# A folded layer norm: centring moved into Wq, the deviation into the exponential's scale, and finer first loads

## The chip, the cores and the metric

The kernel runs on one core of a Trainium2 chip, in one launch. The metric is the device time of one execution in microseconds (us), the median over several runs; lower is better. The engines are TensorE (PE in the profile, with its weight loads as PEld), VectorE (DVE), ScalarE (ACT), GpSimd (POOL) and SyncE (SP), which here only issues DMAs. Each engine works through its own list of instructions in order; they meet at semaphores.

## The reference

One layer of a gated cross-attention model: `x` is (4, 256, 128), the context `ctx` is (4, 1601, 128), everything is fp32.

```python
def layernorm(x): return (x - mean(x)) / sqrt(var(x) + 1e-5)

def xattn(query, key):                       # one head of 128
    Q = query @ Wq.T; K = key @ Wk.T; V = key @ Wv.T
    return softmax(Q @ K.T) @ V

def ffn(h):                                  # mixture of experts
    scores = sigmoid(h @ w_gate.T)           # 16 experts in 4 groups
    # the best 2 groups by the sum of their top 2, then the best 4 experts of those;
    # their scores, normed to a sum of one, are the combine weights
    routed = sum_e combine[e] * ((silu(h @ w1[e].T) * (h @ w3[e].T)) @ w2[e].T)
    shared = (silu(h @ w1s.T) * (h @ w3s.T)) @ w2s.T
    return routed + shared

x = x + tanh(g_xattn) * xattn(layernorm(x), ctx)
x = x + tanh(g_ffn)   * ffn(layernorm(x))
```

## The kernel before

The 1024 queries are 8 tiles of 128, two for each of the 4 batches; tile s belongs to batch s // 2. For each batch the context comes twice: transposed (`cT`, 128 features by 1601 keys, in two buffers), for the scores, and natural (`cN`), for the weighted sum. Wq and Wk are multiplied into one matrix `wqk`, so the scores of a tile are `(xn @ wqk) @ ctx.T` with no keys projected.

**Splits.** The score products run as three fast fp32r products of a high and a low part (`q_hi`, `q_lo`, `cT_hi`, `cT_lo`). ScalarE makes each high part (`cT_high`, L427; `q_high`, L440). The low part is a subtraction: by VectorE for the queries (`q_low`, L618) and for batch 0 (`cT_low0`, L624), by GpSimd for batches 1 to 3 (`cT_low`, L371).

**A tile's attention.** The keys of a tile stand in four PSUM banks of about 400, taken as three chunks: banks 0 and 1, bank 2, bank 3. PE fills a chunk (`score`, L912). VectorE reduces it to its maximum (`chunk_maximum`, L634) and after the third takes the negated maximum of the tile (`maximum`, L640). Then ScalarE writes exp(score - max) with its row sum, chunk by chunk (`exponential`, L445). PE turns the probabilities in pairs of 128 keys (`turn`), ScalarE or VectorE moves them out of PSUM, and PE weighs `cN` with them (`weigh`). From batch 2 on, the rest of an earlier batch is interleaved: `attend`, `residual`, the second norm (`norm_y`), turned and split, and the router's logits.

**Start.** SP loads x of batch 0, then the three chunks of the first `cT`, with x of batch 1 between them, then `cT` of batch 1, the rest of x, and `cN`, weights, `cT` of batch 2 and so on. ScalarE's queue loads Wq and Wk. VectorE first writes the router's constants, takes mean and variance of x (`x_stats`, L607), waits for GpSimd's power -1/2 (`rsqrt`, L363), and writes the normed rows `xn` (`norm_x`, L611). PE turns them (`turn_x`), ScalarE moves them to `xnT`, and PE multiplies by `wqk` (`query`). Until then PE runs products of the identity that nobody reads (`warm`; `WARM` says how many at each of three places). `sel_raw`, a constant for the router, is written by GpSimd into the buffer of `xn` once x has been turned.

**What sets the order.** Everything is written out by hand: the block of each engine is its program. GpSimd's order matters below: `cT_low(2)` in three chunks, a fill and two selects for `sel_raw`, `w_low(0)` (which waits for VectorE's `w_high(0)`), `cT_low(3)` with a power between its chunks, `w_low(1)`, `w_low(2)`. On VectorE `attention_scale(b - 2)` (L656) stands between the second and third chunk maximum of tiles 4 and 6.

After the attention come the router and 18 steps of expert products (two halves of the tokens, eight pairs of experts and the shared one each).

## Time and profile before

| | |
|---|---|
| runs | 124.2, 124.47, 124.88 us; median 124.47 |
| span of the profiled execution | 123.1 us |
| the median less that span | 1.4 us |
| PE busy | 112.3 us, 91% |
| PE weight loads | 94.7 us, 77% |
| VectorE busy | 92.9 us, 75% |
| ScalarE busy | 65.7 us, 53% |
| GpSimd busy | 50.2 us, 41% |
| chain that ended last | PE 37%, VectorE 33%, DMA 11%, issue 7%, ScalarE 7%, GpSimd 2% |
| granted TensorE clock | full in all 40 slices |
| DMA | 9.71 MB, nearly all in the first 26 us |

The profiled execution has no time of its own beside its span; the 1.4 us that the median is longer than the span lie around it. All times below are counted from the start of the span. "Busy" is not "bound": PE at 91% is often working on something that could as well be done later, and what ends a wait is read from the chain and from the bracket behind a row, which gives the idle time of the engine ahead of the instruction and who ended it.

### The profile page before, as it was taken

The page shows a single profiled execution, that of the slowest core. Times are in us where ns is not written, and L with a number is a line of the kernel's source. Part 1 is how long each engine was busy: PE and PEld are TensorE (multiplying, and loading weights), DVE is VectorE, ACT ScalarE, POOL GpSimd, SP SyncE. Part 2 cuts the span into 40 slices and gives each one's busy share as a digit, 9 for nine tenths or more (in the row PEclk, how much of TensorE's full clock was granted, in tenths as well). Part 3 has the DMA queues.
Part 4 walks back from the last instruction along what each step waited for, and adds up shares of the span by engine and source line. Part 5 has one row for each costly group of instructions (what it writes and reads, how often), then busy time and mean ns, then how long its engine had stood idle before and what let it go on. Part 6 is the DMA issues. An engine that isn't in the chain of part 4 may idle for free.

```text
span 123.1 us, 1927 instructions
## 1 busy us (share of the span) xinstructions
PE 112.3 (91%) x584; PEld 94.7 (77%) x584; DVE 92.9 (75%) x259; ACT 65.7 (53%) x144; POOL 50.2 (41%) x45
## 2 busy tenths in 40 slices
PE   5989989979969999999999998969998969999990
PEld 5879968949959889798988887848875748888860
DVE  2678878808998639896799994898999958766442
ACT  4255997476359182747583335328954265644500
POOL 2241903199934806230250230182453547566400
PEclk9999999999999999999999999999999999999999
DMA  3997699950033000000000000000000000020002
GB/s 105 334 367 235 258 413 426 409 204 7 0 66 134 0 0 0 0 0 0 5 0 0 0 3 0 0 0 0 5 0 0 0 0 3 0 88 3 5 0 85
DMA packets 4067, 9.71 MB, mean 79 GB/s; under 512 B 852, under 2 KB 2520, under 8 KB 4056
## 3 DMA queue, kind: packets, MB, share of 16 engines
q1 hardware_dynamic: 3768, 9.45, 20.7%
q10 hardware_dynamic: 288, 0.13, 0.4%
q8 instruction: 5, 0.08, 0.2%
q14 instruction: 6, 0.05, 0.1%
HBM read 9.06 MB, written 0.52 MB: 78 GB/s over the span
## 4 chain that ended last, share of the span: by engine, by line
PE 37%; DVE 33%; DMA 11%; issue 7%; ACT 7%; POOL 2%; DVEq 1%; ACTq 0%
DMA cT<-in_ctxT 9%; PE ps_x L962 6%; PE ps_s L892 5%; PE ps_s L894 5%; PE ps_s L893 5%; DVE attn_scale L663 4%; DVE chunk_max L637 3%; PE ps_x L946 3%; DVE y L683 3%; DVE stats L599 2%; PE ps_x L1041 2%; DMA x_sb<-in_x 2%; PE ps_x L1062 2%; POOL rstd L366 2%; PE ps_x L1064 2%
## 5 line engine op out<-in xcount | busy, mean ns | idle before, releaser
L962 PE MATMUL ps_x<-pT,cN 128*128 128x256 f32 (+1 forms) x104 | 26.9, 381 | 0.2
L416 POOL TENSOR_TENSOR z_lo<-probs,z_hi 128x512 fp32r<-128x512 f32 x11 | 14.2, 1293 | 13.9 <-ACT z_hi L515 13.9
L962 PEld LDWEIGHTS ps_x<-pT,cN 128*128 128x128 f32 (+1 forms) x104 | 17.7, 190 | 2.0 <-issue 0.7
L452 ACT ACTIVATE probs<-ps_s,neg_max 128x800 f32<-128x800 f32 (+2 forms) x21 | 14.6, 705 | 4.1 <-DVE neg_max L643 3.9
L946 PE MATMUL ps_x<-ident,probs 128*128 128x128 f32 (+1 forms) x104 | 16.0, 274 | 0.5 <-ACT probs L452 0.5
L637 DVE TENSOR_REDUCE chunk_max<-ps_s 128x1 f32<-128x800 f32 (+2 forms) x21 | 14.3, 708 | 2.6 <-PE ps_s L894 2.4
L790 DVE TENSOR_TENSOR probs<-probs,ps_s 128x512 f32<-128x512 f32 (+1 forms) x17 | 11.0, 654 | 6.6 <-PE ps_s L894 4.7
L366 POOL TENSOR_TENSOR rstd<-vareps,neghalf 128x2 f32<-128x2 f32 (+1 forms) x7 | 6.3, 900 | 23.3 <-DVE vareps L605 23.3
L464 ACT COPY pT<-ps_x 128x512 f32<-128x512 f32 x16 | 9.4, 586 | 11.2 <-PE ps_x L946 11.1
L509 ACT ACTIVATE probs<-ps_s 128x512 f32<-128x512 f32 (+1 forms) x19 | 10.9, 579 | 8.3 <-PE ps_s L894 8.1
L892 PE MATMUL ps_s<-yT_hi,w_hi 128*128 128x512 f32 x36 | 14.8, 412 | 0.5 <-DVE probs L790 0.5
L376 POOL TENSOR_TENSOR cT_lo<-cT,cT_hi 128x800 fp32r<-128x800 f32 (+2 forms) x9 | 10.5, 1191 | 11.2 <-ACT cT_hi L432 7.3
L946 PEld LDWEIGHTS ps_x<-ident,probs 128*128 128x128 f32 (+1 forms) x104 | 12.7, 140 | 3.0 <-ACT probs L452 0.8
L894 PE MATMUL ps_s<-yT_hi,w_lo 128*128 128x512 f32 x36 | 14.2, 393 | 0.0
L893 PE MATMUL ps_s<-yT_lo,w_hi 128*128 128x512 f32 x36 | 14.0, 390 | 0.0
L892 PE MATMUL ps_s<-cT_hi,q_hi 128*128 128x400 f32 (+1 forms) x28 | 11.5, 410 | 1.0 <-ACT probs L452 0.9
L381 POOL TENSOR_TENSOR w_lo<-w_raw,w_hi 128x1152 fp32r<-128x1152 f32 x3 | 7.9, 2641 | 10.7 <-DVE w_hi L632 10.7
L894 PE MATMUL ps_s<-cT_hi,q_lo 128*128 128x400 f32 (+1 forms) x28 | 9.7, 346 | 0.0
L893 PE MATMUL ps_s<-cT_lo,q_hi 128*128 128x400 f32 (+1 forms) x28 | 9.6, 345 | 0.0
L432 ACT CAST cT_hi<-cT 128x800 fp32r<-128x800 f32 (+2 forms) x12 | 7.0, 641 | 4.6 <-DMA cT<-in_ctxT 4.6
L515 ACT CAST z_hi<-probs 128x512 fp32r<-128x512 f32 x11 | 6.8, 620 | 4.2 <-DVE probs L800 4.2
L416 POOL TENSOR_TENSOR z_lo<-cT,z_hi 128x512 fp32r<-128x512 f32 x5 | 6.6, 1319 | 6.0 <-ACT z_hi L515 6.0
(128 smaller groups left out, 228.3 us busy)
## 6 DMA issues: line engine op xcount, KB each, us to landing
cN<-in_ctxN SPq DMA_DIRECT2D x4, 768.0 KB
cT<-in_ctxT SPq DMA_DIRECT2D x3, 800.5 KB, 11.0
w_raw<-in_w1T SPq DMA_DIRECT2D x1, 576.0 KB, 11.1
w_raw<-in_w3T SPq DMA_DIRECT2D x1, 576.0 KB, 12.0
w_raw<-in_w2T SPq DMA_DIRECT2D x1, 576.0 KB, 3.6
out_T<-xnT SPq DMA_DIRECT2D x4, 128.0 KB, 1.8
cT<-in_ctxT SPq DMA_DIRECT2D x1, 400.0 KB, 3.9
x_sb<-in_x SPq DMA_DIRECT2D x2, 128.0 KB, 3.0
```

Source lines behind the costliest of these rows:

```text
L376: nc.gpsimd.tensor_tensor(cT_lo[:, b % 2, a:e], cT[:, b % 2, a:e], cT_hi[:, b % 2, a:e].bitcast(F32), ALU.subtract).then_inc(s_cTlo, 1)
L416: nc.gpsimd.tensor_tensor(z_lo[:, k, :], z[i % Z_RING], z_hi[:, k, :].bitcast(F32), ALU.subtract).then_inc(s_zlo, 1)
L452: nc.scalar.activation(probs[:, b % 2, qt, a:e].rearrange("p (k w) -> p k w", k=banks), chunk_scores(s, c), ACT.Exp, bias=neg_max[:, s:s + 1],
L464: nc.scalar.copy(pT[0:r, g % PT_RING, 0:w], ps_t[0:r, g % 2, 0:w]).then_inc(s_pT["act"], 1)
L509: nc.scalar.activation(silu[i % 2][:, m], h1[i % 2][:, m], ACT.Silu).then_inc(s_silu, 1)
L637: nc.vector.tensor_reduce(chunk_max[:, s, c:c + 1], chunk_scores(s, c), AX.XY, ALU.max).then_inc(s_cmax, 1)
L790: nc.vector.tensor_tensor(gated[i % 2][:, m], silu[i % 2][:, m], h3[i % 2][:, m], ALU.mult).then_inc(s_gated, 1)
L892: nc.tensor.matmul(out, lh, rh, start=True, stop=False)
L893: nc.tensor.matmul(out, lh, rl, start=False, stop=False)
L894: return nc.tensor.matmul(out, ll, rh, start=False, stop=True)
L946: ins = nc.tensor.transpose(ps_t[0:rows(t), g % 2, o:o + P], probs[:, b % 2, qt, t * P:t * P + rows(t)], ident[:, :])
L962: ins = nc.tensor.matmul(ps_o[:, 0:SEQ], cN[0:r, b, t * D:(t + 1) * D], pT[0:r, g % PT_RING, n * SEQ:(n + 1) * SEQ], start=(t == 0), stop= ...
```

## The change

The first layer norm is no longer computed on x. Its mean is removed by centring the rows of Wq: since the mean of x is subtracted along the same axis that Wq contracts, `(x - mean) @ Wq.T` equals `x @ (Wq - row mean).T`. Its reciprocal deviation is one number for a query, so it multiplies the whole row of scores, and is given to the exponential as its scale.

- **Removed:** `norm_x` of all three groups (8 VectorE instructions) and the wait of PE's transposes for it. `turn_x` now takes `x_sb` as it lands.
- **Added:** `center_wq` on VectorE, a row sum and a fused multiply-add of 128 columns. The product of Wq and Wk waits for it.
- **Maximum:** for each of the 8 tiles a second VectorE instruction of one column. The negated maximum goes to `raw_max` and is multiplied by `rstd` into `neg_max`, with a semaphore wait between the two.
- **Exponential:** 24 instructions get `scale=rstd[:, s:s + 1]`, a value for each partition, where there was the constant 1.
- **First keys:** batch 0's `cT` is loaded, cast and subtracted bank by bank (4 DMAs, 4 casts, 4 subtractions of 400 columns) where it was done chunk by chunk (3 of each, the first of 800). Wk is loaded by SP's queue, between x of batch 0 and the first bank, and no longer by ScalarE's.
- **Moved:** on VectorE the router's constants and `x_stats(1)` now stand behind the splits of batch 0. On ScalarE the move of x comes first, then `wqk`, then the first cast. PE turns x before the product of Wq and Wk. `WARM` has four places.
- `sel_raw` gets a buffer of its own; GpSimd's wait for the third turn of x goes.

```diff
-WARM = (8, 2, 1)
+WARM = (4, 1, 1, 1)
...
             load_x(0)
-            for c, (a, e) in enumerate(CHUNKS):
-                sp.dma_start(cT[:, 0, a:e], ctxT[0][:, a:e]).then_inc(l_cT_first[c], 16)
-                if c == 0:
+            sp.dma_start(wk_sb[:, :], wk).then_inc(l_wk, 16)
+            for k in range(BANKS):
+                m = bank_cols(k)
+                sp.dma_start(cT[:, 0, m], ctxT[0][:, m]).then_inc(l_cT_first[k], 16)
+                if k == 1:
                     load_x(1)
...
                 nc.scalar.activation(probs[:, b % 2, qt, a:e].rearrange("p (k w) -> p k w", k=banks),
                                      chunk_scores(s, c), ACT.Exp, bias=neg_max[:, s:s + 1],
+                                     scale=rstd[:, s:s + 1],
                                      accum_out=chunk_sum[:, s, c:c + 1]).then_inc(s_exp, 1)
...
-            cT_high(0, 0)
+            move_x(0)
             act.wait_ge(s_wqk, 1)
             nc.scalar.copy(wqk[:, :], ps_m[:, 0:D]).then_inc(s_wqk_sb, 1)
-            move_x(0)
+            cT_high0(0)
             q_high(0)
-            cT_high(0, 1)
-            cT_high(0, 2)
+            for k in range(1, BANKS):
+                cT_high0(k)
             move_x(1)
...
+            def center_wq():
+                dve.wait_ge(l_wq, 16)
+                link(nc.vector.tensor_reduce(wq_sum[:, :], wq_sb[:, :], AX.X, ALU.add))
+                nc.vector.scalar_tensor_tensor(out=wq_mid[:, :], in0=wq_sum[:, :].broadcast_to([P, D]),
+                                               scalar=-1.0 / D, in1=wq_sb[:, :], op0=ALU.mult,
+                                               op1=ALU.add).then_inc(s_wqmid, 1)
...
-                nc.vector.tensor_reduce(neg_max[:, s:s + 1], chunk_max[:, s, :], AX.X, ALU.max,
-                                        negate=True).then_inc(s_max, 1)
+                nc.vector.tensor_reduce(raw_max[:, s:s + 1], chunk_max[:, s, :], AX.X, ALU.max,
+                                        negate=True).then_inc(s_rawmax, 1)
+                dve.wait_ge(s_rawmax, s + 1)
+                dve.wait_ge(s_rstd, min(b, NGROUP - 1) + 1)
+                nc.vector.tensor_scalar(neg_max[:, s:s + 1], raw_max[:, s:s + 1], rstd[:, s:s + 1], None,
+                                        ALU.mult).then_inc(s_max, 1)
...
+            center_wq()
+            x_stats(0)
+            cT_low0(0)
+            q_low(0)
+            for k in range(1, BANKS):
+                cT_low0(k)
+            x_stats(1)
             router_constants()
-
-            x_stats(0)
-            norm_x(0)
-            x_stats(1)
-            cT_low0(0)
-            norm_x(1)
-            q_low(0)
-            cT_low0(1)
-            cT_low0(2)
...
+                pe.wait_ge(l_x[k], 16)
                 for n, t in enumerate(group_tiles[k]):
-                    pe.wait_ge(s_xn, t + 1)
-                    ins = nc.tensor.transpose(turned_at[k][:, n * P:(n + 1) * P], xn[:, t, :], ident[:, :])
+                    ins = nc.tensor.transpose(turned_at[k][:, n * P:(n + 1) * P], x_sb[:, t, :], ident[:, :])
...
             warm(WARM[0])
-            pe.wait_ge(l_wq, 32)
-            nc.tensor.matmul(ps_m[:, 0:D], wq_sb[:, :], wk_sb[:, :], start=True, stop=True).then_inc(s_wqk, 1)
             turn_x(0)
             warm(WARM[1])
+            pe.wait_ge(s_wqmid, 1)
+            pe.wait_ge(l_wk, 16)
+            nc.tensor.matmul(ps_m[:, 0:D], wq_mid[:, :], wk_sb[:, :], start=True, stop=True).then_inc(s_wqk, 1)
+            warm(WARM[2])
             pe.wait_ge(s_wqk_sb, 1)
             query(0)
             turn_x(1)
-            warm(WARM[2])
+            warm(WARM[3])
```

VectorE at the start of the program, before: `comb` and `r_masked` are the first and the last of the router's constants, `stats` to `vareps` are `x_stats`, `cT_lo` with 800 columns is the first chunk.

```order
L696 MEMSET comb 128x512
...
L704 MEMSET r_masked 128x4 x4
L599 BN_STATS stats<-x_sb 128x6 x2
L602 BN_AGGR meanvar<-stats 128x2 x2
L605 TENSOR_SCALAR vareps<-meanvar 128x2
L614 TENSOR_SCALAR xn<-x_sb,meanvar,rstd 128x128 x2
L599 BN_STATS stats<-x_sb 128x6 x2
L602 BN_AGGR meanvar<-stats 128x2 x2
L605 TENSOR_SCALAR vareps<-meanvar 128x2
L627 TENSOR_TENSOR cT_lo<-cT,cT_hi 128x800
L614 TENSOR_SCALAR xn<-x_sb,meanvar,rstd 128x128 x2
L621 TENSOR_TENSOR q_lo<-ps_x,q_hi 128x256
L627 TENSOR_TENSOR cT_lo<-cT,cT_hi 128x400
```

The same place now, from the centring of Wq to the second `x_stats`, behind which the constants follow:

```order
L629 TENSOR_REDUCE wq_sum<-wq_sb 128x1
L630 SCALAR_TENSOR_TENSOR wq_mid<-wq_sum,wq_sb 128x128
L614 BN_STATS stats<-x_sb 128x6 x2
L617 BN_AGGR meanvar<-stats 128x2 x2
L620 TENSOR_SCALAR vareps<-meanvar 128x2
L643 TENSOR_TENSOR cT_lo<-cT,cT_hi 128x400
L637 TENSOR_TENSOR q_lo<-ps_x,q_hi 128x256
L643 TENSOR_TENSOR cT_lo<-cT,cT_hi 128x400 x2
L643 TENSOR_TENSOR cT_lo<-cT,cT_hi 128x401
L614 BN_STATS stats<-x_sb 128x6 x2
L617 BN_AGGR meanvar<-stats 128x2 x2
L620 TENSOR_SCALAR vareps<-meanvar 128x2
```

The two pairs of `xn` are gone, the first subtraction is one of 400 columns, and what stood ahead of `q_lo` (the constants, the second `x_stats`) stands behind the last `cT_lo`, ahead of the first `chunk_max`.

VectorE from the second chunk maximum of tile 0, before:

```order
L637 TENSOR_REDUCE chunk_max<-ps_s 128x1 x2
L643 TENSOR_REDUCE neg_max<-chunk_max 128x1
L637 TENSOR_REDUCE chunk_max<-ps_x 128x1 x3
L643 TENSOR_REDUCE neg_max<-chunk_max 128x1
L637 TENSOR_REDUCE chunk_max<-ps_s 128x1 x3
L643 TENSOR_REDUCE neg_max<-chunk_max 128x1
```

and now:

```order
L653 TENSOR_REDUCE chunk_max<-ps_s 128x1 x2
L659 TENSOR_REDUCE raw_max<-chunk_max 128x1
L663 TENSOR_SCALAR neg_max<-raw_max,rstd 128x1
L653 TENSOR_REDUCE chunk_max<-ps_x 128x1 x3
L659 TENSOR_REDUCE raw_max<-chunk_max 128x1
L663 TENSOR_SCALAR neg_max<-raw_max,rstd 128x1
L653 TENSOR_REDUCE chunk_max<-ps_s 128x1 x3
L659 TENSOR_REDUCE raw_max<-chunk_max 128x1
L663 TENSOR_SCALAR neg_max<-raw_max,rstd 128x1
```

Each `neg_max` is now two instructions, the second behind a wait for the first.

PE from its first instruction to the first score product, before:

```order
L1076 MATMUL ps_s<-ident 128x128 x8
L1081 MATMUL ps_x<-wk_sb,wq_sb 128x128
L903 MATMUL ps_x<-ident,xn 128x128 x2
L1076 MATMUL ps_s<-ident 128x128 x2
L909 MATMUL ps_x<-xnT,wqk 128x256
L903 MATMUL ps_x<-ident,xn 128x128 x2
L1076 MATMUL ps_s<-ident 128x128
L892 MATMUL ps_s<-cT_hi,q_hi 128x400
```

and now:

```order
L1093 MATMUL ps_s<-ident 128x128 x4
L919 MATMUL ps_x<-ident,x_sb 128x128 x2
L1093 MATMUL ps_s<-ident 128x128
L1101 MATMUL ps_x<-wk_sb,wq_mid 128x128
L1093 MATMUL ps_s<-ident 128x128
L925 MATMUL ps_x<-xT,wqk 128x256
L919 MATMUL ps_x<-ident,x_sb 128x128 x2
L1093 MATMUL ps_s<-ident 128x128
L908 MATMUL ps_s<-cT_hi,q_hi 128x400
```

The transposes of x come ahead of the product of Wk and Wq, which stands on `wq_mid`.

## Rows read from the trace of the kernel before

**Rows 1.** First line of the page: span and instructions.
```profile
span 123.1 us, 1927 instructions
```
**Rows 2.** Chain that ended last: start us, us, what.
```profile
12.04 11.03 DMA cT<-in_ctxT
```
**Rows 3.** DMA issues: engine, KB, us from issue to landing.
```profile
wq_sb<-in_wq ACTq DMA_DIRECT2D x1, 64.0 KB, 2.5
```
**Rows 4.** Timeline, PE and ScalarE at the start: start us, us, instruction [idle before].
```profile
1.47 3.78 PE L1076 MATMUL ps_s<-ident 128*128 128x128 f32 x16 [1.47 <-POOL ident L360]
...
5.33 0.50 PEld L1081 LDWEIGHTS ps_x<-wk_sb,wq_sb 128*128 128x128 f32 x2 [0.38 <-DMA wk_sb<-in_wk]
...
6.16 0.27 ACT L492 COPY wqk<-ps_x 128x128 f32<-128x128 f32 x1 [0.16 <-PE ps_x L1081]
...
7.20 0.81 PE L909 MATMUL ps_x<-xnT,wqk 128*128 128x256 f32 x2
...
8.04 0.37 ACT L443 CAST q_hi<-ps_x 128x256 fp32r<-128x256 f32 x1 [1.08 <-PE ps_x L909]
```
**Rows 5.** Timeline, VectorE at the start, with ScalarE's first exponential.
```profile
1.04 0.48 DVE L696 MEMSET comb<- 128x512 f32 x1
...
3.14 0.49 DVE L599 BATCH_NORM_STATS2 stats<-x_sb 128x6 f32<-128x128 f32 x2 [1.21 <-DMA x_sb<-in_x]
...
3.94 0.17 DVE L605 TENSOR_SCALAR vareps<-meanvar 128x2 f32<-128x2 f32 x1
...
8.88 1.06 DVE L627 TENSOR_TENSOR cT_lo<-cT,cT_hi 128x400 fp32r<-128x400 f32 x2
...
10.36 0.99 DVE L637 TENSOR_REDUCE chunk_max<-ps_s 128x1 f32<-128x800 f32 x1 [0.42 <-PE ps_s L894]
...
12.68 0.16 DVE L643 TENSOR_REDUCE neg_max<-chunk_max 128x1 f32<-128x3 f32 x1
...
12.87 0.93 ACT L452 ACTIVATE probs<-ps_s,neg_max 128x800 f32<-128x800 f32 x1
```
**Rows 6.** Timeline, 23 to 37 us, the places where an engine waited.
```profile
23.09 1.71 ACT L432 CAST cT_hi<-cT 128x800 fp32r<-128x800 f32 x3 [2.44 <-DMA cT<-in_ctxT]
...
24.03 3.87 POOL L376 TENSOR_TENSOR cT_lo<-cT,cT_hi 128x800 fp32r<-128x800 f32 x3 [3.23 <-ACT cT_hi L432]
...
25.83 1.12 PE L909 MATMUL ps_x<-xnT,wqk 128*128 128x512 f32 x2 [0.76 <-ACT xnT L438]
...
32.16 2.64 POOL L381 TENSOR_TENSOR w_lo<-w_raw,w_hi 128x1152 fp32r<-128x1152 f32 x1
...
32.24 2.58 DVE L663 TENSOR_SCALAR attn_scale<-inv_sum,tgates 128x2 f32<-128x2 f32 x1
...
35.66 0.93 ACT L452 ACTIVATE probs<-ps_s,neg_max 128x800 f32<-128x800 f32 x1 [1.49 <-DVE neg_max L643]
...
36.73 0.45 PE L892 MATMUL ps_s<-cT_hi,q_hi 128*128 128x400 f32 x1 [0.91 <-ACT probs L452]
```
**Rows 7.** Groups by shape, ScalarE: xcount | busy us, mean ns | idle before.
```profile
L452 ACT ACTIVATE probs<-ps_s,neg_max 128x800 f32<-128x800 f32 x7 | 6.5, 930 | 4.1 <-DVE neg_max L643 3.9
...
L452 ACT ACTIVATE probs<-ps_s,neg_max 128x400 f32<-128x400 f32 x7 | 4.1, 588 | 0.0
...
L509 ACT ACTIVATE probs<-ps_s 128x256 f32<-128x256 f32 x2 | 0.7, 382 | 1.2 <-PE ps_s L894 1.2
```
**Rows 8.** Timeline, tile 5's exponential, then GpSimd and VectorE at 60 to 64 us.
```profile
43.43 0.93 ACT L452 ACTIVATE probs<-ps_s,neg_max 128x800 f32<-128x800 f32 x1 [1.87 <-DVE neg_max L643]
...
60.68 2.65 POOL L381 TENSOR_TENSOR w_lo<-w_raw,w_hi 128x1152 fp32r<-128x1152 f32 x1 [5.95 <-DVE w_hi L632]
...
60.90 2.45 DVE L663 TENSOR_SCALAR attn_scale<-inv_sum,tgates 128x2 f32<-128x2 f32 x1
...
63.58 0.17 DVE L661 RECIPROCAL inv_sum<-row_sum 128x2 f32<-128x2 f32 x1
63.78 0.23 DVE L663 TENSOR_SCALAR attn_scale<-inv_sum,tgates 128x2 f32<-128x2 f32 x1
```

More of the change, by code:

```diff
@@ L94, in build @@
         wv_sb = sb("wv_sb", [P, D])
+        wq_sum = sb("wq_sum", [P, 1])
+        wq_mid = sb("wq_mid", [P, D])
         wqk = sb("wqk", [P, D])
@@ L189, in build @@
         s_tg = sem("s_tg")
+        s_wqmid = sem("s_wqmid")
         s_wqk = sem("s_wqk")
@@ L437, in move_x @@
                 cols = group_cols(k)
-                nc.scalar.copy(xnT[:, cols], turned_at[k][:, 0:cols.stop - cols.start]).then_inc(s_xT_sb, 1)
+                nc.scalar.copy(xT[:, cols], turned_at[k][:, 0:cols.stop - cols.start]).then_inc(s_xT_sb, 1)
             def q_high(k):
@@ L837, in _ @@
                         yT_low(b - 2)
-                    if b == 1 and qt == 0:
-                        norm_x(2)
                     if qt == 1 and b >= 1:
```

63 lines of the change are left out of this document (32 added, 31 removed).

## Prediction

> **What bounds the kernel now.** I read the page's span first [rows 1], then the chain that ended last, then the timeline of the places that the chain names, with the bracket behind each row. The reader should see in the chain that the start of the kernel is not one dependent line. A first line runs from the landing of x over the norm, the transpose and the query product to `q_hi` at 8.04 us and on to the first chunk maximum at 10.36 [rows 4, 5]. But then the chain goes over a DMA: the keys of batch 2 are issued at 12.04 and take 11.03 us to land [rows 2]. ScalarE has then been idle for 2.44 us and casts them at 23.09; GpSimd, which sat idle for 3.23 us, takes their low part from 24.03 on; PE waits 0.76 us for ScalarE ahead of the third query product [rows 6]. GpSimd works almost without a pause from 24.03 until `w_lo` ends at 34.80, and VectorE's `attn_scale`, an instruction on two columns, takes 2.58 us because it started 0.08 us after `w_lo` and ended 0.02 us behind it [rows 6]. Only then can VectorE take the third chunk maximum of tile 4, and ScalarE, idle for 1.49 us, starts the exponential at 35.66; PE waited 0.91 us for that [rows 6].
>
> So there are two gates that do not hang on how early the scores begin: the landing at 23.07, and GpSimd's run from there to 34.80. Behind them, tiles 4 to 7 form a line in which VectorE's maximum, ScalarE's exponential and GpSimd's work take turns.
>
> **The start, part by part.** The norm goes from the line: x lands at 3.11 (the first `stats` starts at 3.14 after 1.21 us of idleness), and the turned, unnormed x can be on its way by then [rows 5]. What is late next is `wqk`. Wq is issued at 0.80 and lands 2.5 us later [rows 3], at 3.3. Its row sum and the multiply-add, bounded by 0.16 us (3 columns) and 0.99 us (800 columns) for one reduction [rows 5], I take at 0.3 each: `wq_mid` at 3.9. PE's eight warm instructions at 3.78 / 16 = 0.24 us each end at 3.4, the two transposes at 3.8, one more warm product at 4.3 [rows 4]. Wk landed just ahead of 5.33 [rows 4]; now it is ahead of the keys on its queue, so between 3.6 and 5.3, and I take the near end. From there the trace's own steps: 0.83 us from the product to the copy of `wqk` (5.33 to 6.16), 0.27 for the copy, 0.1 to the query, 0.9 from the query to `q_hi` (7.20 to 8.04, with its weight load ahead), 0.37 for `q_hi` [rows 4]. That makes `q_hi` end at T = 6.8 instead of 8.41, with 7.8 if Wk is late. The first score product can start 1.6 us (or 0.6) earlier.
>
> The gain is not carried on, because the next reader of the scores is VectorE and its list has grown at this place. Before, it went from the end of `q_hi` to the first chunk maximum in 1.95 us (8.41 to 10.36) with 0.42 idle in it [rows 5]. Now there are three `cT_lo` of 400 columns at 1.06 / 2 = 0.53, 1.6 us; the second `x_stats`, 3.14 to 4.11, 0.97; and the router's constants, 1.04 to 1.93, 0.9, which lay in idle time before [rows 5]. With 0.45 for `q_lo` that is 3.9 us: the first chunk maximum starts at 6.8 + 3.9 = 10.7, 0.3 later than before (bounds: 0.2 earlier if `q_hi` ends at 6.3, 1.3 later if Wk is late). PE's products of 0.2 to 0.4 us are done by then at either rate.
>
> Then come the scaled maximum and the exponential, priced below at 0.25 and 0.1 a tile. With two tiles in a row (0 and 1), tile 2's exponential and the products behind it come 0.3 + 2 x 0.35 = 1.0 us later than before. The first gate hides this: ScalarE has 2.44 us of room before 23.09, PE 0.76 us before 25.83 [rows 6]. The 0.3 that PE is over meets the second gate, where GpSimd's run, not PE, ends last. A gain at the start would be hidden by the same two. I put the whole start at 0, between -0.3 and +0.6. The finer banks, the new place of Wk's load and the smaller `WARM` all end in that number; the bytes ahead of batch 2's keys are the same.
>
> The third `norm_x` (in the 20 to 22 us of VectorE that precede the landing) and the separate `sel_raw` give nothing for the same reason: GpSimd still gets to `sel_raw` only behind the low part of batch 2.
>
> **The maximum.** Before, one reduction of 0.16 us [rows 5]. Now the scaling waits for it: a dependent pair starts 0.20 us apart (63.58 to 63.78), and the multiplication by a per-partition value takes 0.23 us when nothing holds it [rows 8]. So `neg_max` is ready 0.20 + 0.23 - 0.16 = 0.27 us later; I take 0.25, because the first start in the pair is that of a 0.17 us instruction. The same kind of instruction took 2.58 and 2.45 us beside `w_lo` [rows 6, 8]. For tiles 4 to 7 GpSimd should be idle where the scaling falls (for tile 4: `w_lo` is over at 34.80, the scaling falls at 35.6). Tiles 0, 1 and 3 fall into `cT_low`, ahead of the gates.
>
> **The exponential.** No row shows a per-partition scale; the per-partition bias is the nearest. An exponential with it takes 588 ns at 400 columns and 930 at 800, 0.855 ns a column; a silu without it takes 382 ns at 256, so 382 + 144 x 0.855 = 505 at 400: the bias costs 0.08 us [rows 7]. A second such operand costs between 0 and 0.1 us for each instruction. Within a tile the three follow each other closely, and the next one's set-up can lie beside the one running; so I take 0.09 for the tile (bounds 0 and 0.27). The Trainium skill ("ScalarE: Activation LUTs", section "What ACT_TABLE_LOAD costs") puts each [128,1] pointer operand at about 93 ns, against this change; this trace's bias agrees with 0.08. By that figure on all 24 instructions the estimate would be 2.2 us of ScalarE; the sum here takes the part on the line.
>
> **The line behind the second gate.** From 34.8 on:
>
> - Tile 4: 0.25 for the maximum, on the line (ScalarE waited 1.49 us for it), and 0.09 for the exponential, for which PE waited [rows 6]. +0.34.
> - Tile 5: ScalarE waited 1.87 us for `neg_max` [rows 8]. Its maximum comes behind `y`, which hangs on GpSimd's run over batch 3's keys, which waits for casts behind tile 4's exponentials; so the 0.34 is carried and 0.34 added. +0.68.
> - Tile 6: again on the line for its own tile, but PE arrives at the next scores almost together with the exponential, and the line to tile 7 goes over `attend`, `residual` and the second norm, which start from PE and not from this exponential. I let its 0.34 be hidden: +0.6 to 0.7 arrives at tile 7.
> - Tile 7: 0.34 once more. It is carried over `yT_hi`, `w_hi` and the last `w_lo` (60.68, 2.65 us) into `attn_scale` (60.90, 2.45 us) [rows 8]. +1.0.
>
> Behind 63.3 nothing is changed, and the router and the expert steps start that much later. The sum: 0 + 1.0, against the span: 123.1 + 1.0 = 124.1, and with the 1.4 us between the span and the median, 125.5 us. Bounds: scale operand free and half of a tile hidden, 0.5; all three exponentials of a tile at 0.09 on the line, and tile 6 not hidden, 4 x (0.25 + 0.27) = 2.1.
>
> **Rivals.**
>
> *A tax, but smaller (124.8).* The scale costs nothing, and one of the maxima falls into slack: two times 0.25 less rounding, 0.3. For it: PE and the exponential are close in tiles 5 and 6. Against it: the waits in rows 6 and 8 name `neg_max` itself, with over a microsecond.
>
> *The start breaks through (126.3).* VectorE's first chunk maximum slips by over 1 us (Wk late), and the scalings of tiles 0 and 1 are held by GpSimd's `cT_low(1)`, as `attn_scale` was. Each may be held for up to one such instruction, 3.87 / 3 = 1.3 us [rows 6]. PE then passes its 0.76 us by well over one, and 0.8 of it outlasts the second gate: 124.47 + 1.0 + 0.8. For it: the 2.58 us of `attn_scale`. Against it: from 23.09 on GpSimd's run does not care. The Trainium skill ("SBUF — State Buffer", section "Who interferes with whom") calls the port pair of GpSimd and VectorE a lock for the whole instruction, and lists `tensor_scalar` among those that take it; the trace agrees with 2.58 against 0.23 us, on two columns. Whether one column is held too no row here shows.
>
> *Faster: `attn_scale` gets in ahead of `w_lo` (123.7).* It was 0.08 us too late at 32.24 [rows 6]. If GpSimd comes to `w_lo(0)` later than VectorE comes to `attn_scale` (GpSimd held up by the new scaling of tile 3, or VectorE earlier), the 2.58 us become 0.23. The exponential of tile 4 is then ready over 1.5 us earlier, of which PE can use the 0.91 us that it waited; tile 7's 0.34 and a part of tile 5's fall into the new slack's end: -0.9 + 0.1. It decides when the two starts change order. Against it: PE, and with it VectorE, should be some tenths later there, not earlier.
>
> **How the numbers follow.** Forecast 0.45, with its own range 125.0 to 126.2; smaller tax 0.20; start breaks through 0.14; faster by the race 0.16; anything else 0.05. A measurement here tells about 0.5% from no change, 0.6 us, so "same" is 123.85 to 125.1. Slower: the forecast but for its lowest tenth, the breakthrough, and little of the smaller tax, 0.58. Same: most of the smaller tax, and a third of the race, 0.26. Faster: the rest, 0.16. The range is 123.8 to 126.9: it takes in the upper half of the race's case and most of the breakthrough, with some 0.1 left out on each side.
>
> **What would show it.** In the changed profile: `q_hi` of the first group ending near 6.8; the first chunk maximum near 10.7 and right behind the constants, with no idle ahead of it; the first exponential at 13.4 or later; ScalarE still waiting for the DMA until about 23.1; `attn_scale` still of over 2 us, ended with `w_lo` near 34.8; tile 4's exponential near 36.0 and tile 7's 0.9 later than before; the mean of an exponential near 0.68 us at 400 columns. I am wrong if ScalarE does not wait at 23 us, if `attn_scale` takes 0.23 us near 32, or if the scalings of tiles 4 to 7 take over a microsecond.

## The result and the profile after

| | before | after |
|---|---|---|
| median | 124.67 us (124.2 to 125.56, 4 runs) | 126.41 us (126.34 to 126.83, 4 runs) |
| after / before | | 1.0176, 95% interval 1.0137 to 1.0215 |
| span of the profiled execution | 123.1 | 125.0 |
| end of `q_hi` of the first group | 8.41 | 6.68 |
| first `chunk_max` starts | 10.36 | 11.18 |
| first exponential starts | 12.87 | 13.94 |
| casts of batch 2's keys start | 23.09 | 23.59 |
| third query product starts | 25.83 | 26.32 |
| exponential of tiles 4, 5, 6, 7 starts | 35.66, 43.43, 50.84, 56.77 | 36.40, 44.70, 52.63, 58.66 |
| `attn_scale` at 63 us ends | 63.35 | 65.52 |

The change makes the kernel slower, by 1.7 us between the medians, 1.9 between the profiled spans and 2.2 by the ratio. The forecast was 125.5, that is +1.0 on the 124.47 of the first three runs before. Here and below a ratio compares only the runs that lie within 1.5% of their kernel's fastest, while a median takes in all of them.

The head of the page of the changed kernel, the totals and the shares of the chain:

```profile
span 125.0 us, 1927 instructions
...
PE 111.4 (89%) x576; PEld 92.7 (74%) x576; DVE 92.8 (74%) x262; ACT 67.9 (54%) x145; POOL 49.4 (40%) x45
```

ScalarE is busy 2.2 us longer, all of it in the exponentials, and PE and VectorE do not work longer at all: the span grew in waits. Its groups by shape (xcount | busy us, mean ns | idle before), first ScalarE's, then the two instructions of the maximum, which answer to [rows 7] and to the one `neg_max` of [rows 5]:

```profile
L466 ACT ACTIVATE probs<-ps_s,neg_max,rstd 128x800 f32<-128x800 f32 x7 | 7.1, 1019 | 6.9 <-DVE neg_max L663 4.5 <-PE ps_x L963 2.3
...
L466 ACT ACTIVATE probs<-ps_s,neg_max,rstd 128x400 f32<-128x400 f32 x7 | 4.8, 679 | 0.0
...
L663 DVE TENSOR_SCALAR neg_max<-raw_max,rstd 128x1 f32<-128x1 f32 x8 | 1.7, 214 | 0.3
L659 DVE TENSOR_REDUCE raw_max<-chunk_max 128x1 f32<-128x3 f32 x8 | 1.2, 156 | 0.3
```

The scale operand costs 89 ns at 800 columns and 91 at 400. The scaling of the maximum takes 214 ns on the mean of all eight, and each of the eight takes 213 to 215 ns, so none of them was held. The timeline of the changed kernel (start us, us, instruction [idle before]), at the start and at the two gates:

```profile
3.37 0.29 DVE L629 TENSOR_REDUCE wq_sum<-wq_sb 128x1 f32<-128x128 f32 x1 [2.41 <-DMA wq_sb<-in_wq]
...
3.69 0.29 DVE L630 SCALAR_TENSOR_TENSOR wq_mid<-wq_sum,wq_sb 128x128 f32<-128x128 f32 x1
...
4.18 0.65 PE L1101 MATMUL ps_x<-wk_sb,wq_mid 128*128 128x128 f32 x2
...
6.31 0.37 ACT L457 CAST q_hi<-ps_x 128x256 fp32r<-128x256 f32 x1 [0.75 <-PE ps_x L925]
...
8.31 0.53 ACT L439 CAST cT_hi<-cT 128x401 fp32r<-128x401 f32 x1 [0.79 <-DMA cT<-in_ctxT]
...
8.87 0.58 DVE L643 TENSOR_TENSOR cT_lo<-cT,cT_hi 128x401 fp32r<-128x401 f32 x1 [0.68 <-ACT cT_hi L439]
...
11.18 0.99 DVE L653 TENSOR_REDUCE chunk_max<-ps_s 128x1 f32<-128x800 f32 x1
...
11.37 3.30 POOL L387 TENSOR_TENSOR cT_lo<-cT,cT_hi 128x800 fp32r<-128x800 f32 x3 [0.25 <-ACT cT_hi L446]
...
13.69 0.21 DVE L663 TENSOR_SCALAR neg_max<-raw_max,rstd 128x1 f32<-128x1 f32 x1
...
23.59 1.72 ACT L446 CAST cT_hi<-cT 128x800 fp32r<-128x800 f32 x3 [1.35 <-DMA cT<-in_ctxT]
...
26.32 1.13 PE L925 MATMUL ps_x<-xT,wqk 128*128 128x512 f32 x2
...
32.65 2.63 POOL L392 TENSOR_TENSOR w_lo<-w_raw,w_hi 128x1152 fp32r<-128x1152 f32 x1
32.74 2.57 DVE L683 TENSOR_SCALAR attn_scale<-inv_sum,tgates 128x2 f32<-128x2 f32 x1
...
36.40 1.02 ACT L466 ACTIVATE probs<-ps_s,neg_max,rstd 128x800 f32<-128x800 f32 x1 [1.73 <-DVE neg_max L663]
```

The rows show the early line gain what was forecast (`wq_mid` ready at 3.98, `q_hi` at 6.68), and lose it on the way to the first `chunk_max`: the last bank of the keys came only at 8.3, and VectorE waited 0.68 us for its high part with the second `x_stats` and the constants still ahead of it. Then come the two gates of [rows 6], the same as before: ScalarE waits for the landing (1.35 us now, 2.44 before), and `attn_scale` starts 0.09 us behind `w_lo` and ends with it. All of it stands 0.5 us later, as the landing does.

The chain of the changed kernel (start us, us, what) shows how near the other line has come:

```profile
26.47 0.98 PE ps_x L925 x2
...
32.74 2.58 DVE attn_scale L683
```

Before, the chain came here over the DMA [rows 2]; now it comes over PE's own list, in which it finds no gap from 20.96 to 30.95. The late start has nearly caught up with the late landing: PE has 0.25 us of idleness ahead of the weight load of the third query. But a chain follows what releases an instruction, not what holds it. PE's scores release VectorE's two chunk maxima at 30.97, `attn_scale` follows in VectorE's own list at 32.74, and it lasts until `w_lo` is over at 35.28, 0.48 later than before, and `w_lo` ends a run of GpSimd that begins behind the casts at 23.59. So the 0.5 at tile 4 is the landing's.

Where the 1.9 us arise, read from these starts. From the casts to tile 4's exponential it took 12.57 us before and 12.81 now: 0.50 came with the landing, 0.24 with the maximum. From tile 4 to tile 7 it took 21.11 and now 22.26: by tiles +0.53, +0.52, +0.10. From tile 7 to the end of `attn_scale` 6.58 and now 6.86: +0.28. The sum is 0.50 + 0.24 + 1.15 + 0.28 = 2.17, of which 0.3 is given back by the end.

### The profile page after: what moved, and what is told of

Read it like the earlier page. It is cut to its first block, busy times and chain, and to the rows that moved or that the text cites. A ratio compares the mean times of both kernels' runs of the same rounds, so it can differ in the third digit from the quotient of the medians.

```text
span 125.0 us, 1927 instructions
## 1 busy us (share of the span) xinstructions
PE 111.4 (89%) x576; PEld 92.7 (74%) x576; DVE 92.8 (74%) x262; ACT 67.9 (54%) x145; POOL 49.4 (40%) x45
## 2 busy tenths in 40 slices
DMA packets 4211, 9.71 MB, mean 78 GB/s; under 512 B 868, under 2 KB 2792, under 8 KB 4200
## 4 chain that ended last, share of the span: by engine, by line
PE 42%; DVE 31%; ACT 10%; issue 9%; DMA 4%; SPq 2%; DVEq 1%; ACTq 0%
PE ps_x L979 8%; PE ps_s L908 7%; ACT probs L466 6%; PE ps_s L910 6%; PE ps_s L909 6%; DVE attn_scale L683 4%; PE ps_x L963 4%; DMA cT<-in_ctxT 4%; DVE chunk_max L653 3%; DVE y L703 2%; PE ps_x L1058 2%; PE ps_x L1079 2%; PE ps_x L1081 2%; DVE probs L808 2%; PE ps_x L1078 2%
## 5 line engine op out<-in xcount | busy, mean ns | idle before, releaser
L466 ACT ACTIVATE probs<-ps_s,neg_max,rstd 128x800 f32<-128x800 f32 (+2 forms) x21 | 16.5, 794 | 6.9 <-DVE neg_max L663 4.5
L377 POOL TENSOR_TENSOR rstd<-vareps,neghalf 128x2 f32<-128x2 f32 (+1 forms) x7 | 5.6, 804 | 29.1 <-DVE vareps L620 29.1
L908 PEld LDWEIGHTS ps_s<-cT_hi,q_hi 128*128 128x128 f32 x28 | 5.3, 188 | 6.4 <-ACT probs L466 5.4
```

What stands on the lines that cost most here:

```text
L466: nc.scalar.activation(probs[:, b % 2, qt, a:e].rearrange("p (k w) -> p k w", k=banks), chunk_scores(s, c), ACT.Exp, bias=neg_max[:, s:s + 1],
L908: nc.tensor.matmul(out, lh, rh, start=True, stop=False)
```

## The experiments

The theory after the result: two costs that are independent of each other. A *tax* of a full 0.5 us a tile (scaling 0.25, three exponentials of 0.09 each), paid by three of the tiles 4 to 7; and a *later landing* of batch 2's keys, which comes from the new loads at the start. The rival: the start itself (the list of VectorE, the folded norm) breaks through. Every kernel was timed beside the kernel before on the same chip. There the kernel before had a median of 124.26 us beside the changed kernel once more, the two halves of the tax and the old loads, and 124.46 us on each of the two chips of the others. For each the time of three marks is given: casts of batch 2 / exponential of tile 4 / exponential of tile 7 (before: 23.09 / 35.66 / 56.77).

**The changed kernel once more**, with no edit.

> The changed kernel once more, as the mate of the others on the same chip. Both theories: 1.7 to 2.2 us slower than before. In its profile the casts of batch 2's keys start at 23.4 to 23.7 us, against 23.09 before; if they start near 23.1 here and the time still comes out 2 us up, the half microsecond at the first gate was chance and the tax is larger than I read.

Measured: 126.92 us (125.77 to 127.87, 6 runs), ratio 1.0179 (1.0134 to 1.0224); marks 24.76 / 37.57 / 59.80. Timeline of this run:

```profile
24.76 1.72 ACT L446 CAST cT_hi<-cT 128x800 fp32r<-128x800 f32 x3 [2.75 <-DMA cT<-in_ctxT]
...
37.57 1.02 ACT L466 ACTIVATE probs<-ps_s,neg_max,rstd 128x800 f32<-128x800 f32 x1 [1.74 <-DVE neg_max L663]
```

The casts were expected at 23.4 to 23.7. The distance between the two marks is 12.81 us again, though the landing is 1.17 us later than in the other profile of the same kernel (this profile is of the longest of the six executions, 127.87 us). So the landing moves by itself, ScalarE waits 2.75 us for it, and everything to tile 4 hangs rigidly on it.

**Without the scale operand:** the exponentials get the constant 1, so this kernel does not divide its scores by the deviation.

```diff
                                      chunk_scores(s, c), ACT.Exp, bias=neg_max[:, s:s + 1],
-                                     scale=rstd[:, s:s + 1],
```

> The changed kernel with the exponential's scale left at the constant 1; the scores of this run are therefore not divided by the deviation. Tax theory: each exponential is 0.09 us shorter, a tile's three 0.27 shorter, and on the line of tiles 4 to 7 three to four such savings arrive: 0.8 to 1.1 us faster than the changed kernel, 0.9 to 1.2 slower than before. Rival (a tile's later exponentials hide it, and the loss is at the start): 0.1 to 0.4 faster than the changed kernel.

Measured: 125.56 us (124.41 to 127.08, 9 runs), ratio 1.006 (1.0024 to 1.0096); marks 22.57 / 34.92 / 56.54. Groups by shape:

```profile
L466 ACT ACTIVATE probs<-ps_s,neg_max 128x800 f32<-128x800 f32 x7 | 6.5, 929 | 5.5 <-DVE neg_max L662 5.4
...
L466 ACT ACTIVATE probs<-ps_s,neg_max 128x400 f32<-128x400 f32 x7 | 4.1, 589 | 0.0
```

The operand's 0.09 us are back, and tiles 4 to 7 take 21.62 us: of the 1.15 that this stretch had grown, 0.64 went with the scale and 0.51 stayed with the maximum. The 0.28 behind tile 7 went too. The median is 1.4 below the 126.92 of the changed kernel, where 0.8 to 1.1 was expected; what this profile has beyond 0.64 + 0.28 is 0.46 us between the casts and tile 4, and that is not the scale's (see the tax alone, below).

**Without the scaling of the maximum:** one reduction, as before; the negated raw maximum goes into the exponential as its bias. A bias common to numerator and row sum cancels, so softmax allows it while the exponents stay in range.

```diff
-                nc.vector.tensor_reduce(raw_max[:, s:s + 1], chunk_max[:, s, :], AX.X, ALU.max, negate=True)
-                dve.wait_ge(s_rawmax, s + 1)
-                nc.vector.tensor_scalar(neg_max[:, s:s + 1], raw_max[:, s:s + 1], rstd[:, s:s + 1], None, ALU.mult)
+                nc.vector.tensor_reduce(neg_max[:, s:s + 1], chunk_max[:, s, :], AX.X, ALU.max, negate=True)
```

> The changed kernel with the maximum as one reduction again: the negated maximum goes to the exponential unscaled, which shifts every score of a row by the same amount and so drops out of the softmax. Tax theory: 0.25 us less in each tile, of which three to four arrive: 0.7 to 1.0 us faster than the changed kernel. Rival (the maximum falls into slack, the exponential's scale and the start are all of it): under 0.3 faster.

Measured: 125.36 us (124.14 to 126.34, 10 runs), ratio 1.0045 (1.0012 to 1.0077); marks 22.90 / 35.46 / 57.09. That is 1.6 below 126.92 in the median, where 0.7 to 1.0 was expected. The stretches explain 0.25 + 0.63 of it, and the landing of this profile is earlier too. From the casts to tile 4 it is 12.56 us, as before, and from tile 4 to 7 21.63. The two halves of the tax are of one size, about 0.25 us a tile each. Alone they give the stretch 0.51 and 0.52, together 1.15: 0.1 more comes only with both.

**Neither of the two:** both edits in one kernel, which again does not divide its scores by the deviation.

> The changed kernel with neither the scaled maximum nor the scale of the exponential (its scores are not divided by the deviation); the start and the loads stay as changed. Tax theory: the line from batch 2's casts to tile 7 takes what it takes in the kernel before (12.6 us to tile 4's exponential, then 21.1 to tile 7's), and the time is within 0.5 us of before; what is left over is the difference in when batch 2's keys land. Rival (the start costs something that passes the gates): 1 us slower than before or more, with the casts no later than 23.1 us.

Measured: 125.36 us (122.95 to 125.83, 6 runs, the other five from 124.92 up); marks 23.18 / 35.74 / 56.87. The stretches are those of before to 0.02 us (12.56 and 21.13), so the tax is complete with these two. The span is 123.2, as before. But the median is 0.9 above the kernel before, though the profile shows nothing of it. That is more than the 0.5 expected and less than the 1.0 or more of the rival. No ratio can be given: five of the six executions lie over 1.5% above the sixth, which is faster than the kernel before. So something may be left that not every execution has, and this run alone does not show it.

**The tax alone on the kernel before:** a column of ones multiplies the maximum and is the exponential's scale; the norm stays where it was.

```diff
+                                     scale=ones[:, s:s + 1],
...
-                nc.vector.tensor_reduce(neg_max[:, s:s + 1], ...)
+                nc.vector.tensor_reduce(raw_max[:, s:s + 1], ...)
+                nc.vector.tensor_scalar(neg_max[:, s:s + 1], raw_max[:, s:s + 1], ones[:, s:s + 1], None, ALU.mult)
```

> The kernel before with the two costs alone: a column of ones multiplies the maximum in a second instruction and is given to the exponential as its scale; norm, loads and order are those of before. Tax theory: 12.8 us from batch 2's casts to tile 4's exponential, 22.2 to 22.3 from there to tile 7's, 6.85 from there to the end of attn_scale, together 1.6 to 1.8 us more, and the time is 1.4 to 1.9 us slower than before. Rival (most of the loss is the start or the loads): 0.3 to 0.8 slower.

Measured: 125.69 us (125.17 to 126.37, 6 runs), ratio 1.0119 (1.008 to 1.0157); marks 22.39 / 34.74 / 56.99. Tiles 4 to 7 take 22.25 us, as in the changed kernel, and from tile 7 to the end of `attn_scale` it is 6.86 as there. From the casts to tile 4 it is 12.35, where 12.8 was expected. The rows of this kernel say why:

```profile
28.26 1.15 POOL L401 TENSOR_SCALAR_AFFINE_SELECT xn<-xn 128x1024 f32<-128x1024 f32 x1
...
29.12 0.90 DVE L637 CAST w_hi<-w_raw 128x1152 fp32r<-128x1152 f32 x1
...
29.55 1.47 POOL L404 TENSOR_SCALAR_AFFINE_SELECT xn<-xn 128x1024 f32<-128x1024 f32 x1
```

In the kernel before, the same place reads:

```profile
28.94 1.96 POOL L397 TENSOR_SCALAR_AFFINE_SELECT xn<-xn 128x1024 f32<-128x1024 f32 x1
...
29.14 0.75 DVE L632 CAST w_hi<-w_raw 128x1152 fp32r<-128x1152 f32 x1
```

There VectorE's `w_hi` starts 0.20 us behind GpSimd's first select, which then takes 1.96 us, and the second takes 1.15. Here it starts 0.86 us behind the first, which takes 1.15, and the second takes 1.47. So `w_lo` starts 8.60 us behind the casts in place of 9.07. The changed kernel has the long form (1.94), the one without the scale operand the short one (1.15, 1.47). So the order of `w_hi` and the selects moves the second gate by 0.47 us, by itself. The tax costs 1.2 us between the medians and 1.5 by the ratio, without the folded norm; 1.4 to 1.9 was expected, without this gain.

**The old loads in the changed kernel:** three chunks for the first `cT`, Wk on ScalarE's queue.

```diff
-            sp.dma_start(wk_sb[:, :], wk).then_inc(l_wk, 16)
-            for k in range(BANKS):
...
-                sp.dma_start(cT[:, 0, m], ctxT[0][:, m]).then_inc(l_cT_first[k], 16)
...
+            for c, (a, e) in enumerate(CHUNKS):
+                sp.dma_start(cT[:, 0, a:e], ctxT[0][:, a:e]).then_inc(l_cT_first[c], 16)
...
+            act.dma_start(wk_sb[:, :], wk).then_inc(l_wk, 16)
```

> The changed kernel with the loads of before: batch 0's keys in three DMAs, Wk on ScalarE's queue; casts and subtractions stay bank by bank. If the two more issues on SP's queue delay batch 2's keys, their casts start near 23.1 us again instead of 23.6, and 0.4 to 0.5 us comes back. If the late landing is chance or comes from elsewhere, the casts start where the changed kernel's do, and the time is within 0.2 us of it; Wk late (5.3 us) then costs nothing either, since the gate hides it.

Measured: 125.99 us (125.82 to 127.11, 6 runs), ratio 1.0139 (1.0099 to 1.018), 0.9 below the median of the changed kernel on the same chip, though the intervals of the two ratios overlap; marks 23.30 / 36.17 / 58.43. Timeline:

```profile
5.02 0.76 PE L1100 MATMUL ps_x<-wk_sb,wq_mid 128*128 128x128 f32 x2 [0.53 <-DMA wk_sb<-in_wk]
...
14.26 1.02 ACT L465 ACTIVATE probs<-ps_s,neg_max,rstd 128x800 f32<-128x800 f32 x1 [1.99 <-DVE neg_max L662]
...
23.30 1.71 ACT L445 CAST cT_hi<-cT 128x800 fp32r<-128x800 f32 x3
...
27.48 1.02 PE L924 MATMUL ps_x<-xT,wqk 128*128 128x512 f32 x2
...
36.17 1.02 ACT L465 ACTIVATE probs<-ps_s,neg_max,rstd 128x800 f32<-128x800 f32 x1 [0.45 <-DVE neg_max L662]
```

Here the first gate really opens: no wait for the DMA at 23.30, the start is the late one (first exponential 14.26, 1.39 later than before). PE reaches the third query at 27.48, 1.65 later than before, and tile 4's exponential is 0.51 later. Of that 0.51 about half is the scaled maximum. The rest comes through the casts, which start 0.21 later than before; `w_lo` is over at 35.05, 0.25 later. So the second gate hides the rest of even such a delay. In the median this is still the faster kernel of the two.

**The new loads alone on the kernel before,** the counterpart: four banks and Wk on SP's queue, all else as before.

```diff
-            for c, (a, e) in enumerate(CHUNKS):
-                sp.dma_start(cT[:, 0, a:e], ctxT[0][:, a:e]).then_inc(l_cT_first[c], 16)
+            sp.dma_start(wk_sb[:, :], wk).then_inc(l_wq, 16)
+            for k in range(BANKS):
+                sp.dma_start(cT[:, 0, m], ctxT[0][:, m]).then_inc(l_cT_first[chunk_of_bank(k)], 16)
```

> The kernel before with the new loads alone: Wk on SP's queue behind x, batch 0's keys in four DMAs by banks; everything else as before, the first cast waits for two banks. Six profiles with the new loads so far cast batch 2's keys at 22.57 to 24.76 us (mean 23.5), four with the old ones at 22.39 to 23.30 (mean 22.9). If the loads are the cause, this kernel is 0.4 to 0.9 us slower than before. If the late landings were chance or come from the rest of the changed start, it is within 0.3 us of before.

Measured: 125.29 us (123.34 to 126.75, 12 runs) beside 124.46 for the kernel before, +0.8; marks 22.76 / 35.32 / 56.45. The ratio, 0.999 (0.9935 to 1.0046), shows no loss, but it rests on the five runs nearest to a lone 123.34; the other eleven begin at 124.52. The loss that was expected, 0.4 to 0.9, is thus seen in the median alone. The profile is of an execution of 124.53 us, at the low end (span 122.8).

**The fold without tax and with the old loads:** what is left of the change is the folded norm (the deviation again left out) and the new order of the start.

> The changed kernel without the scaled maximum and without the scale (its scores are not divided by the deviation), and with the loads of before: what is left of the change is the folded norm and the rearranged start. If the gates hide the start, it is within 0.4 us of before. If the start passes the gates, as its third query product at 27.5 us in the run with the old loads may mean (25.8 before), it is 0.5 to 1.2 slower, and PE's query product starts later than 26.3 us with no wait for ScalarE ahead of it.

Measured: 124.23 us (123.74 to 124.94, 12 runs) beside 124.46, ratio 0.9986 (0.9955 to 1.0018); marks 23.08 / 35.64 / 56.75. Timeline:

```profile
23.08 1.72 ACT L445 CAST cT_hi<-cT 128x800 fp32r<-128x800 f32 x3 [2.13 <-DMA cT<-in_ctxT]
...
25.82 1.12 PE L920 MATMUL ps_x<-xT,wqk 128*128 128x512 f32 x2 [0.47 <-ACT xT L451]
...
35.64 0.93 ACT L465 ACTIVATE probs<-ps_s,neg_max 128x800 f32<-128x800 f32 x1 [1.49 <-DVE neg_max L658]
```

The first exponential is 0.56 us later than before (13.43), and at 23.08, 25.82 and 35.64 nothing of that is left. The fold itself is worth nothing and costs nothing that could be told from zero: by the ratio, between 0.6 us faster and 0.2 slower. Beside the kernel with neither half of the tax it isolates the loads: 125.36 against 124.23, +1.1 between medians of 6 and 12 runs, on two chips whose medians of the kernel before were both 124.46.

Three comparisons give the loads 0.8, 0.9 and 1.1 us in the median. The ratios do not confirm it: 0.999 in the first, overlapping intervals in the second, none in the third. What the profiles show is a shift: with the new loads the casts of batch 2 started at 22.57, 22.76, 22.90, 23.18, 23.59, 23.86 and 24.76 (seven profiles of six kernels, mean 23.4), with the old ones at 22.39, 22.62, 23.08 and 23.09, where they waited for the DMA (mean 22.8). They come later on average, though the two ranges overlap, and they scatter over 2.2 us in place of 0.7 (1.3 without the longest execution, 24.76).

The bytes set the two apart more clearly. These are the issues of batch 0's natural keys and of w1, and GB/s in 40 slices of the span, before:

```profile
4.08 0.49 SPq L336 DMA_DIRECT2D cN<-in_ctxN  x1
...
8.61 0.47 SPq L345 DMA_DIRECT2D w_raw<-in_w1T  x1
...
GB/s 105 334 367 235 258 413 426 409 204 7 0 66 134 0 0 0 0 0 0 5 0 0 0 3 0 0 0 0 5 0 0 0 0 3 0 88 3 5 0 85
```

and in the changed kernel:

```profile
5.01 0.43 SPq L347 DMA_DIRECT2D cN<-in_ctxN  x1
...
9.49 0.47 SPq L356 DMA_DIRECT2D w_raw<-in_w1T  x1
...
GB/s 90 264 367 287 200 405 417 396 278 15 0 90 102 0 5 0 0 0 0 0 0 5 0 3 0 0 0 0 5 0 0 0 0 3 0 89 0 5 0 84
```

With two more DMAs ahead of them, the big loads are issued 0.9 us later. Added up from this row over the first 15 us, each of the seven profiles with the old loads has moved 3.8 to 4.0 MB, and each of the seven with the new ones 3.6 to 3.7. The means differ by 0.26 MB. At the 0.41 MB per us that the next slices move, that is an estimated 0.6 us, the distance of the two means above. Batch 2's keys themselves are not issued later: at 11.95 now, at 12.04 before.

**The selects early, in the kernel before:** to test the second gate. The fill and the two selects of `sel_raw` get a buffer of their own and stand between `cT_low(1)` and `cT_low(2)`, in GpSimd's idle time. That also takes them out of reach of `w_hi`.

```diff
             for c in range(NCH):
                 cT_low(1, c)
+            nc.gpsimd.memset(sel_raw[:, :], 0.0)
+            nc.gpsimd.affine_select(...)        # and the second
...
             for c in range(NCH):
                 cT_low(2, c)
-            (the same three instructions)
```

> The kernel before with a buffer of its own for sel_raw, whose fill and two selects GpSimd does between the low parts of batches 1 and 2, in time in which it is idle. Gate theory (GpSimd's run from 24 to 34.8 us decides tile 4): w_lo starts when w_hi is done, near 30 us, attn_scale is released near 32.7 instead of 34.8, tile 4's exponential starts at 34.0 to 34.3, and PE uses the 0.9 us that it waited: 0.7 to 1.0 us faster than before. Rival (PE would end last at once, or the port is held elsewhere instead): within 0.3 us of before.

Measured: 123.46 us (123.06 to 125.33, 12 runs), ratio 0.9927 (0.9903 to 0.995); marks 22.62 / 33.59 / 55.10. Timeline:

```profile
22.62 1.72 ACT L431 CAST cT_hi<-cT 128x800 fp32r<-128x800 f32 x3 [1.99 <-DMA cT<-in_ctxT]
...
29.50 2.65 POOL L381 TENSOR_TENSOR w_lo<-w_raw,w_hi 128x1152 fp32r<-128x1152 f32 x1 [2.07 <-DVE w_hi L631]
...
31.77 0.40 DVE L662 TENSOR_SCALAR attn_scale<-inv_sum,tgates 128x2 f32<-128x2 f32 x1
...
33.59 0.94 ACT L451 ACTIVATE probs<-ps_s,neg_max 128x800 f32<-128x800 f32 x1
```

`w_lo` is over at 32.15, `attn_scale` takes 0.40 us where it took 2.58 [rows 6], and ScalarE no longer waits for the maximum of tile 4. The casts to tile 4 take 10.97 us in place of 12.57; 0.9 of the 1.6 are left in the ratio. This kernel is faster than both, and the version to keep. How much of the 1.6 is the selects' own time and how much the 0.8 us by which `w_hi` lengthened one of them was not separated.

**The same edit in the changed kernel.**

> The same move of the fill and the selects in the changed kernel. Gate theory: 0.7 to 1.1 us faster than the changed kernel, so 0.8 to 1.3 slower than before, as the tax behind tile 4 stays. Rival: no change against the changed kernel.

Measured: 125.32 us (124.41 to 126.14, 12 runs), ratio 1.0067 (1.0039 to 1.0096); marks 23.86 / 34.95 / 57.44, `attn_scale` 0.41. The gain is at least as large here (the ratio falls by 0.011, between two chips), and the distance to the kernel before with the same edit is 1.9 us, the size of the change's loss. The second gate did not cause the loss and did not hide it.

**Both gates opened in the kernel before:** also w1 and w3 are issued behind batch 2's keys.

```diff
                     sp.dma_start(cT[:, b % 2, :], ctxT[b]).then_inc(l_cT[b], 16)
+                    if b == 2:
+                        for k, w in enumerate((w1T, w3T)):
+                            sp.dma_start(w_raw[:, k, :], w).then_inc(l_w[k], 16)
```

> The kernel before with both gates moved: sel_raw in a buffer of its own and made early by GpSimd, and batch 2's keys issued ahead of the 1.15 MB of w1 and w3. At some 0.4 MB a microsecond the keys should land 2 to 3 us earlier, near 20.5 us, so ScalarE casts them as soon as it is done with tile 2 (20.7), PE no longer waits ahead of its third query product (25.83 becomes 25.0), and 0.6 to 0.9 us come on top of the 0.9 of the early selects: 1.4 to 1.9 us faster than before. If the first gate is worth nothing once the second is open: 0.9 faster, as the early selects alone.

Measured: 123.79 us (123.32 to 125.52, 12 runs), ratio 0.9934 (0.9902 to 0.9965); marks 21.06 / 34.28 / 55.80. Timeline:

```profile
21.06 1.72 ACT L432 CAST cT_hi<-cT 128x800 fp32r<-128x800 f32 x3
...
21.39 2.68 DVE L614 TENSOR_SCALAR xn<-x_sb,meanvar,rstd 128x128 f32<-128x128 f32 x4 [0.55 <-POOL rstd L367]
...
22.01 3.98 POOL L377 TENSOR_TENSOR cT_lo<-cT,cT_hi 128x800 fp32r<-128x800 f32 x3 [0.66 <-PE ps_s L894]
...
24.13 0.33 PE L903 MATMUL ps_x<-ident,xn 128*128 128x128 f32 x1 [0.48 <-DVE xn L614]
...
26.15 1.02 PE L909 MATMUL ps_x<-xnT,wqk 128*128 128x512 f32 x2
```

The landing no longer holds anyone, the casts start 1.56 us earlier than with the early selects alone, and nothing comes of it: the 1.4 to 1.9 us expected did not appear. GpSimd's `cT_lo` now lies over the third norm, whose four instructions take 2.68 us in place of the 1.11 they take in the kernel with the early selects alone. PE waits for them and starts the third query at 26.15. That is the collision which a transfer that lands earlier sets off.

**All good halves together:** the fold with one reduction, the old loads, early selects, w1 and w3 behind the keys.

> The changed kernel with one reduction for the maximum, the old loads and both gates moved: does the folded norm pay once nothing hides the start? Its scale still costs some 0.8 us in tiles 4 to 7, and its start was later than that of before, not earlier. Tax theory: 0.3 to 1.0 us faster than before, and 0.8 to 1.4 slower than the kernel before with both gates moved. Rival (the shorter start shows at last): as fast as that one or faster.

Measured: 124.82 us (123.72 to 125.35, 12 runs), ratio 1.0009 (0.9973 to 1.0045); marks 22.93 / 35.28 / 57.15. That is 1.0 above the kernel before with both gates opened, as expected (0.8 to 1.4), but not faster than the kernel before, which was expected too (0.3 to 1.0). No gate waits. Of the late start (first exponential 14.88, 1.45 later than in that kernel) 0.98 reaches the third query (27.13) and 1.00 tile 4's exponential, and the scale's half of the tax remains. In none of the arrangements tried here does the fold pay.

## Why the prediction was right, and where it was not

- **Direction and place: right.** The start is hidden, the line from tile 4 on pays. The fold without tax and with the old loads shows the first at 124.23 against 124.46, the tax alone on the kernel before the second at +1.2 to 1.5.
- **The marks of the start.** `q_hi` 6.68 (forecast 6.8), first `chunk_max` 11.18 (10.7), first exponential 13.94 (at least 13.4). The step "three `cT_lo` of 400 columns", 1.6 us in a row, missed that the last bank lands at 8.3 and that VectorE idles 0.68 us for it. The first `chunk_max` does come right behind the constants, as forecast.
- **The maximum, 0.25 a tile: right.** 12.57 to 12.81 at tile 4, and 0.51 for the two further tiles that pay, in the kernel without the scale operand.
- **The exponential, 0.09 a tile: mis-sized.** This is the term of the sum that failed. The price of one operand was right (89 to 91 ns, with bounds of 0 to 0.1). The reason given for counting it once was "the next one's set-up can lie beside the one running". It does not: the three instructions of a tile each grow in full, 0.27 a tile, the upper bound. The Trainium skill ("ScalarE: Activation LUTs", section "What ACT_TABLE_LOAD costs") adds about 93 ns for each per-partition pointer operand; this trace agrees, with 91. The prediction's estimate by that page of 2.2 us of ScalarE is what the busy time shows, 65.7 to 67.9.
- **Which tiles pay: the number was right, the tiles not quite.** The forecast let tiles 4, 5 and 7 pay and tile 6's own share be hidden. The growth was 0.24 up to tile 4, 0.53 to tile 5, 0.52 to tile 6, only 0.10 to tile 7, and 0.28 behind it. So the maxima of tiles 4, 5 and 6 and the exponentials of 4, 5 and 7 arrive; what is hidden but for 0.10 is tile 6's exponentials and tile 7's maximum. Together that is three taxes of 0.52 and the 0.10, or 1.67, against 3 x 0.34 = 1.0 forecast.
- **"The bytes ahead of batch 2's keys are the same", so the landing is: wrong.** It was 0.50 later in this pair of profiles, and 0.6 between the means of seven and four. The start's bounds of -0.3 to +0.6 held the 0.50 by luck: the cause is one that the text had ruled out. The end of the chain before went over exactly this transfer [rows 2], so its place in the queue should have been priced, not only its bytes.
- **The rivals.** "The start breaks through" named 126.3, near the result, but its mechanism did not occur. The scaling of tile 0 at 13.69 lies inside GpSimd's `cT_lo` (11.37 to 14.67) and took 0.21 us, not up to 1.3; and ScalarE still waited 1.35 us for the DMA. Only with Wk late, under the old loads, did the start pass the first gate; tile 4 was then 0.51 late, of which about half was the scaled maximum. The race of `attn_scale` kept its order: 0.09 us behind `w_lo`, 0.08 before. That something could be won there was right: an earlier `w_lo` won 0.9 us.

The median after, 126.41, lies inside the stated range of 123.8 to 126.9, which was drawn wide for the rivals, but above the 125.0 to 126.2 of the forecast itself. The upper bound of its sum, +2.1, would have given 126.6 and not 126.2. The two misses, 0.54 for the scale (3 x 0.18) and 0.50 for the landing, have the same sign.

**What stays open** is how much of the loss the new loads make, since the medians show 0.8 to 1.1 us and the ratios do not, and which part of them does it. The profile offers two more DMA issues ahead on SP's queue and smaller packets for the first keys (4211 packets in place of 4067, for the same 9.71 MB). Neither was tried alone, and neither were Wk's place and the banks. In the medians the parts tried alone on or against the kernel before add up: 1.2 for the tax, 0.8 for the loads and -0.2 for the fold make 1.8, near the 1.7 of the table. On the chip of its second measurement the change cost 2.7.

## What to carry to other kernels

Price an operation added to every tile from the stretch where the line passes through it, count it there with every instruction that it touches, and do not let set-up hide behind a predecessor unless a row shows it. When a chain goes over a late transfer, changing the loads at the start is a change of that transfer, even with equal bytes; time it apart from the rest. And before shortening a start, look for the wait that ends last behind it: here moving three GpSimd instructions into idle time won 0.9 us, and 1.7 us less to the first `q_hi` won nothing.
